# A two-layer graph network on one core: order of the setup, of one ring's coefficients, of the last tiles and of the result's store

### Which function is being tuned?

```python
def layer0(x, src, dst, W, b, gamma, beta):
    # self loops are added; norm = dinv[src] * dinv[dst]
    msg = (x @ W)[src] * norm[:, None]
    y = relu(segment_sum(msg, dst, N) + b)
    return gamma * (y - mean(y, 0)) * rsqrt(var(y, 0) + 1e-5) + beta

def layer1(h, src, dst, etype, norm, weight, w_comp, bias):
    # weight: 8 bases of 128 x 128; w_comp: 32 types x 8 bases
    msg = sum over b of (h[src] @ weight[b]) * w_comp[etype][:, b]
    return relu(segment_sum(msg * norm, dst, N) + bias)

x = layernorm(x + layer0(x, ...))
x = layernorm(x + layer1(x, ..., edge_weight1, ...))
```

### What does the change do?

In the setup VectorE makes the scaled rows and their three parts first, and keys, tables and the packed window starts after them. The first product of layer 1 waits for the evicted degree rows only as far as its bank needs. The coefficients of ring 1 are formed right behind ring 0's first pick, ahead of ring 0's first tiles. The last ring's second half goes through the bases in one step of eight tiles, instead of two of four, and its windows are added in one run. The result is stored by pairs of blocks, 12 transfers and two for the rest, instead of 26.

```diff
-    STEPS = RINGS + 2
+    STEPS = RINGS + 1
@@ SyncE
-            for h in range(HB):
-                if h % 4 < 2:
-                    sp.wait_ge(s_outr, h // 4 * 2 + h % 4 + 1)
-                else:
-                    sp.wait_ge(s_outrb, h // 4 * 2 + h % 4 - 1)
-                n = block_rows(h)
-                for r0, r1 in ((0, n // 16 * 16), (n // 16 * 16, n)):
-                    if r1 > r0:
-                        sp.dma_start(out[h * P + r0:h * P + r1, :], Y[r0:r1, h, :]).then_inc(s_out, 16)
-            sp.wait_ge(s_out, 16 * (HB + 1))
+            for q in range(HB // 4):
+                for made, h in ((s_outr, 4 * q), (s_outrb, 4 * q + 2)):
+                    sp.wait_ge(made, 2 * q + 2)
+                    sp.dma_start(out[h * P:(h + 2) * P, :].rearrange("(h p) f -> p h f", p=P),
+                                 Y[:, h:h + 2, :]).then_inc(s_out, 16)
+            sp.wait_ge(s_outr, HB // 2 + 1)
+            for r0, r1 in ((0, NTAIL // 16 * 16), (NTAIL // 16 * 16, NTAIL)):
+                sp.dma_start(out[(HB - 1) * P + r0:(HB - 1) * P + r1, :], Y[r0:r1, HB - 1, :]).then_inc(s_out, 16)
+            sp.wait_ge(s_out, 16 * (HB // 2 + 2))
@@ TensorE
-            pe.wait_ge(s_dbc, QH)
             for q in range(QH):
                 hs, cols = four(q)
+                if q < 4:
+                    pe.wait_ge(s_dbc, min(q + 5, QH))
                 if q < BOTH:
                     pe.wait_ge(s_zadd, n_pass * (2 * NB) + 4)
@@ TensorE
                 coefs(w * RINGS)
                 whole_pick(w, 0, 0)
+                pe.wait_ge(s_S, w * (2 * RINGS) + 4)
+                coefs(w * RINGS + 1)
                 tiles_of(w, 0, first)
                 sources(1, w * RINGS * 2 + 4)
                 whole_pick(w, 0, 1)
                 tiles_of(w, 0, second)
-                coefs(w * RINGS + 1)
                 whole_pick(w, 1, 0)
@@ TensorE
-                for q in second:
-                    tiles_of(w, RINGS - 1, range(q, q + 1))
-                    through_bases(w, RINGS - 1, RINGS - 2 + q, range(q, q + 1), 3 - q)
+                tiles_of(w, RINGS - 1, second)
+                through_bases(w, RINGS - 1, RINGS - 1, second, 1)
@@ VectorE
             dve.wait_ge(s_edges, 4)
-            pair_starts().then_inc(s_two, 1)
-            done(v.tensor_scalar(int_a[:, :], src_i[:, 0:TILES], 127, None, ALU.bitwise_and))
-            done(v.tensor_copy(keylo[:, 1, :], int_a[:, :]))
-            done(v.tensor_scalar(int_a[:, :], src_i[:, 0:TILES], 7, None, ALU.logical_shift_right))
-            done(v.tensor_copy(src_hi[:, :], int_a[:, :]))
-            make_keys()
             dve.wait_ge(s_deg, 1)
             done(v.reciprocal(dinv[:, :], dinv[:, :]))
             dve.wait_ge(s_lx, 32)
...
                 v.tensor_tensor(Xp[2][:, hs, :], diff[:, hs, :], Xp[1][:, hs, :], ALU.subtract).then_inc(s_xs, 1)
+
+            done(v.tensor_scalar(int_a[:, :], src_i[:, 0:TILES], 127, None, ALU.bitwise_and))
+            done(v.tensor_copy(keylo[:, 1, :], int_a[:, :]))
+            done(v.tensor_scalar(int_a[:, :], src_i[:, 0:TILES], 7, None, ALU.logical_shift_right))
+            done(v.tensor_copy(src_hi[:, :], int_a[:, :]))
+            make_keys()
+            pair_starts().then_inc(s_two, 1)
 
             dve.sem_inc(s_zadd, 4)
             dve.sem_inc(s_oh, OHS)
@@ VectorE
-                n = min(HALF, len(tiles))
-                for j0 in range(tiles.start, tiles.stop, n):
-                    at += starts(i * RING + j0, n)
+                for j0 in range(tiles.start, tiles.stop, HALF):
+                    at += starts(i * RING + j0, HALF)
@@ VectorE
-                add_tiles(w, RINGS - 1, RINGS, range(HALF, HALF + QUAD), 1)
-                add_tiles(w, RINGS - 1, RINGS + 1, range(HALF + QUAD, RING), 0)
+                add_tiles(w, RINGS - 1, RINGS, range(HALF, RING), 1)
```

### What does the profiler show before the change?

One profiled execution on the slowest core, in us unless ns is written; L12 is line 12 of the kernel. 1 busy time (PEld: TensorE's weight loads), 2 busy tenths in 40 slices (PEclk: granted clock), 3 DMA queues, 4 the chain that ended last, 5 costly groups with the idle time before them and its releaser, 6 DMA issues.

```text
span 754.5 us, 17139 instructions
## 1 busy us (share of the span) xinstructions
PE 624.2 (83%) x5034; PEld 497.8 (66%) x5034; DVE 580.1 (77%) x1861; ACT 267.3 (35%) x623; POOL 513.9 (68%) x591
## 2 busy tenths in 40 slices
PE   3178999999986189899999999988988999999781
PEld 1146999889973056676777666666666677767581
DVE  7997999999847978877777777777777677777336
ACT  2285777777715732112211212112112221111203
POOL 2017777777786466777777777777777777777742
PEclk9999999999998579999999999999999999999955
DMA  6042222222210222222222222222222222221202
GB/s 166 0 146 80 76 78 78 78 77 76 80 46 0 89 74 59 69 66 66 71 75 66 66 66 66 68 68 66 66 66 66 66 76 70 67 67 52 67 19 86
DMA packets 37284, 52.56 MB, mean 70 GB/s; under 512 B 11107, under 2 KB 25066, under 8 KB 37258
## 3 DMA queue, kind: packets, MB, share of 16 engines
q0 software_dynamic: 17792, 36.47, 17.2%
q1 hardware_dynamic: 16676, 13.60, 6.1%
q10 hardware_dynamic: 2790, 2.20, 1.1%
HBM read 46.62 MB, written 5.60 MB: 69 GB/s over the span
## 4 chain that ended last, share of the span: by engine, by line
POOL 33%; issue 21%; DVE 21%; PE 10%; DMA 9%; ACT 2%; DVEq 2%; POOLq 1%; ACTq 1%; SPq 0%
POOL keys_room L557 30%; DMA keys_room<-x_dram,idx 7%; DVE keys_room L1130 6%; POOL late L467 3%; DVE oh_src L1129 3%; PE ring_ps L947 2%; DVE sum L1151 2%; PE z_ps L961 2%; PE misc L915 2%; DVE Y L1151 1%; PE z_ps L812 1%; DMA late<-xs_dram,idx 1%; DVE stats L1273 1%; DMA Xs<-in_src_dram 1%; PE ring_ps L858 1%
## 5 line engine op out<-in xcount | busy, mean ns | idle before, releaser
L557 POOL DMA_INDIRECT keys_room<-x_dram,idx x364 | 345.8, 950 | 119.4 <-issue 107.7
L915 PE MATMUL misc<-Xparts,sum 128*128 128x384 bf16 x1300 | 230.4, 329 | 3.4 <-DVE keys_room L1300 3.3
L1291 DVE TENSOR_TENSOR sum<-misc,node_id 128x3200 bf16<-128x3200 f32 x53 | 184.7, 3486 | 14.6 <-PE misc L903 14.5
L915 PEld LDWEIGHTS misc<-Xparts,sum 128*128 128x128 bf16 x1300 | 128.6, 100 | 78.0 <-DVE keys_room L1300 4.5
L727 ACT COPY late<-ring_ps 128x384 f32<-128x384 f32 x104 | 49.5, 478 | 324.7 <-PE ring_ps L947 324.7
L947 PE MATMUL ring_ps<-room,keys_room 128*128 128x96 f32 x832 | 128.4, 283 | 40.7 <-DMA keys_room<-x_dram,idx 40.6
L947 PEld LDWEIGHTS ring_ps<-room,keys_room 128*128 128x128 f32 x832 | 114.3, 193 | 58.9 <-DMA keys_room<-x_dram,idx 52.7
L812 PE MATMUL z_ps<-room,Xparts 128*128 128x216 bf16 x1200 | 151.9, 257 | 0.3 <-ACT room L646 0.3
L467 POOL DMA_INDIRECT late<-xs_dram,idx x128 | 122.3, 956 | 37.6 <-issue 33.9
L646 ACT CAST room<-ring_ps 128x300 bf16<-128x300 f32 x288 | 113.5, 411 | 36.7 <-PE ring_ps L803 25.7
L1355 DVE TENSOR_TENSOR late<-late,z_ps 128x12 f32 x416 | 69.7, 168 | 65.0 <-PE z_ps L961 11.3
(11 more groups left out here) (184 smaller groups left out, 470.8 us busy)
## 6 DMA issues: line engine op xcount, KB each, us to landing
types<-in_edge_type_dram SPq DMA_DIRECT2D x111, 64.0 KB
keys_room<-x_dram,idx POOLq DMA_INDIRECT x364, 2.5
late<-xs_dram,idx POOLq DMA_INDIRECT x128
x_dram<-Xs SPq DMA_DIRECT2D x6, 256.0 KB
out_dram<-Y SPq DMA_DIRECT2D x24, 64.0 KB
xs_dram<-Xparts SPq DMA_DIRECT2D x1, 1248.0 KB
xs_dram<-Xparts SPq DMA_DIRECT2D x1, 1056.0 KB
W<-in_L_gnn_weight_dram ACTq DMA_DIRECT2D x1, 512.0 KB, 5.8
```

The source lines that it names most:

```text
L557: g.indirect_dma_start(G[:, q, :], None, x1_dram[:, :], bass.IndirectOffsetOnAxis(ap=idx[:, b, j:j + 1], axis=0)).then_inc(s_g[q], 16)
L915: last = t.matmul(misc[0][:, 0:3 * D], oh_pick[:, n, h, :], Xparts[:, h, :, :].rearrange("p c f -> p (c f)"), start=(h == 0), stop=(h == H ...
L1291: v.tensor_tensor(oh_pick[:, n, :, :], misc[1][:, n * P:(n + 1) * P].unsqueeze(1).to_broadcast([P, HB, P]), node_id[:, :].unsqueeze(2).to_ ...
```

### What were the times without the change?

| | |
|---|---|
| median of 3 executions | 755.0 us (752.93 to 758.01) |
| profiled execution, its span | 756.32 us, 754.5 us |
| busy: TensorE, VectorE, ScalarE, GpSimd | 83%, 77%, 35%, 68% |
| GpSimd's indirect DMAs | 128 (layer 1) at 956 ns, 364 (layer 2) at 950 ns, 0.30 us between two |
| keys and tables on VectorE, in setup | 26.07 to 31.98 us |
| scaled rows and their splitting on VectorE | 32.24 to 42.94 us |
| first and 18th one-hot pair of layer 1 | 43.14 us, about 49.8 us |
| first gather of layer 1 | 54.47 us |
| TensorE's waits for gathers of layer 1, from 44 to 90 us | 3.2 us in 5 |
| `dbc` matmuls; last eviction of them; first product with W0 | 220.17 to 226.78; 227.35; 227.59 us |
| first product's eviction on VectorE | 229.71 us, after the merges that end at 229.09 us |
| last gather issued; last tile's addition ends | 720.81 us; 734.0 us |
| last normalised block | 749.35 us |

### What did the forecast say?

GpSimd's row gathers, one per 1.25 us almost without a gap, were taken as the bound. Savings of 2.6 + 0.6 + 3.4 + 2.7 + 2.7 = 12.0 us gave 743.0 from 755.0, stated as 743.5, range 739.5 to 748.0.

### Did it help?

The kernel now needs 1.2% less time.

The changed kernel takes 745.6 us (745.06 to 746.82), beside 753.96 us (752.91 to 758.01) for the kernel before: a ratio of 0.9879, 95% interval 0.985 to 0.9909. The two medians differ by 8.4 us; the ratio, which rests on means, stands for 9.1 us, with 6.9 to 11.3 us as its interval. The profiled execution has a span of 743.6 us, 10.9 us less than the 754.5 us of before. That difference is no measure of the gain: the profiled execution of before took 756.32 us, 2.4 us above the median of its kernel, and that of the changed kernel 745.47 us, which is its median.

A forecast was written before the change was run, and what follows sets the result against it.

The forecast's parts named there:

- Setup: Start of layer 1: the rows' store begins near 35.8 instead of 41.30, first gather near 51.9, 2.6 us saved.
- waits for VectorE there: Layer 1, where VectorE is as full as GpSimd: shares of the predicted gain may be lost in such waits.
- TensorE's waits for gathers: Start of layer 1: TensorE's 3.2 us of waits for the first gathers shrink like GpSimd's wait.
- Between the layers: Between layers 1 and 2: the first product need not wait for the degree rows' last two evictions, 0.6 us.
- Ring 1's coefficients: Layer 2's first rings: coefficients behind the first pick remove 4.7 us of GpSimd's 4.98 us idle; 3.4 us stay.
- the give-back: Ahead of ring 2: indices still come at 298.89 us, GpSimd ready at 297.8, so 1.1 us returns as a wait.
- Tail: Behind the last gather: one 3.65 us pass through the bases goes, 2.7 us saved.
- its 731.3: Tail: landing near 724, eviction 0.5, a pass 3.7 and eight additions 2.3 give 731.3 instead of 734.0.
- Store: End of program: with 14 issues instead of 26 the last falls near 750.3, 2.7 us saved.

### Why the prediction's range held while one of its terms failed

The prediction was 743.5 us, from 739.5 to 748.0, with 0.86 for faster by over 1%. The kernel takes 745.6 us against 753.96, a ratio of 0.9879, whose interval ends at 0.9909, just short of 1%. The direction and the range held; the gain is 8.4 us by the medians and 9.1 by the ratio where 11.5 were forecast. One term of the forecast's sum, 2.7 us for the store, was worth nothing, and the range was wide enough to take that in.

The main cause of the gain is that GpSimd, whose row gathers follow one another every 1.25 us with nearly no gap and so set the pace of both layers, starts its first run 3.1 us earlier and loses 3 us less at the start of its second, and that the tail behind its last gather has one pass of 16 matmuls less. The effects, one by one:

| | predicted, us | measured, us | how it was measured |
|---|---|---|---|
| rows stored ahead of tables and keys | 2.6 | 2.3 | from an early cast on VectorE to layer 1's last gather, 194.80 and 192.53 us; put back alone: ratio 0.9914 |
| first product not behind all `dbc` evictions | 0.6 | 0.5 | from layer 1's last gather to layer 2's first, 44.99 and 44.53 us; from traces alone |
| ring 1's coefficients earlier | 3.4 | 2.9 | from layer 2's first to its last gather, 460.17 and 457.29 us; put back alone: ratio 0.9923 |
| last eight tiles as one | 2.7 | 2.4 | from the last gather to the first transposition at the same clock, 13.37 and 10.96 us; put back alone: ratio 0.9904 |
| store by block pairs | 2.7 | 0.0 | from the first normalised block to the end, 14.06 us with either; put back alone: ratio 0.9874 |
| sum | 12.0 | 8.1 | |

The sum of the measured terms, 8.1 us, agrees with the 8.4 us of the medians and with the interval of the ratio (6.9 to 11.3 us); each term is a difference of single executions, so no closer agreement means anything. Where a part was put back alone, its ratio less 0.9879 gives 0.35% (2.6 us), 0.44% (3.3 us), 0.25% (1.9 us) and nothing, in the order of the table. The intervals of these ratios reach 0.2 to 0.3% to either side, and so a difference of two is uncertain by as much as most of these values: the times alone show none of the parts firmly, and the distances give the sizes.

**Setup: right in its reason, and near in its figure because two misses cancel.** The forecast was that the store of the scaled rows lands earlier, that GpSimd then waits only for one-hots that start 0.9 us later, and that 2.6 us are saved. GpSimd had waited until 53.51 us for that store. With the store issued at 35.47 instead of 41.30 us it waits only for VectorE's one-hots, and its first gather comes at 50.86 instead of 54.47 us; with the old order put back alone it came at 54.01 us. On a count from the early cast on VectorE, which leaves out that the input stage of this execution was 0.5 us quicker by itself, the first gather is 3.1 us earlier and the one-hots start only 0.2 us later, not 0.9. Of the 3.1 us, 0.9 us were lost again inside layer 1: its 128 gathers took 162.04 us from first to last instead of 161.18, and 161.24 with the old order put back, while the six traces with the new order have 162.0 to 162.8 us. So the last gather is 2.3 us earlier (1.5 to 2.5 us over these six). The loss lies in the gathers themselves: the rows of all 128 add up to 123.3 us instead of 122.5, with five of 1.13 or 1.14 us that the kernel before does not have, and the idle time between them is the same (36.8 and 36.7 us). The forecast had feared waits for VectorE there; they did not grow. Why some gathers take longer was not tried. TensorE's waits for gathers between 44 and 90 us fell from 3.2 us to 0.5, as forecast, but from 90 us to the end of the layer they rose from 2.6 us to 4.3.

**Between the layers: near, from traces alone.** The forecast was 0.6 us, as the first product need not wait for the last two evictions of the degree rows. TensorE's wait of 0.81 us ahead of that product is gone. At layer 2's first gather 0.5 us of it are left, and 0.1 to 0.5 us in the four traces with the new wait and a granted clock under 1.00 between the layers. No run put the wait back alone.

**Ring 1's coefficients: right, with the give-back foreseen but too small.** The forecast was that coefficients formed earlier take away GpSimd's stop ahead of ring 1, 4.7 us, and that 1.1 us come back ahead of ring 2. ScalarE's evictions of ring 0 stood behind one-hots that waited for these coefficients. GpSimd's idle time of 4.98 us ahead of ring 1 is gone, and a stop of 1.88 us stands ahead of ring 2, of which 0.3 us is the usual gap: 1.6 us came back. The forecast compared the start of ScalarE's copy of the indices (298.89 us) with the time at which GpSimd would be ready (297.8 us), but the gather follows the start of that copy by another 0.97 us (295.23 and 296.20 us after the change). Counted from layer 2's first gather, TensorE released the indices 0.45 us earlier than assumed, which took back half of that miss. The forecast's own terms, 4.7 less 1.1, give 3.6 us and not the 3.4 that it carried on. With the coefficients put back alone GpSimd stood 4.74 us again, and its 364 gathers took 459.79 us from first to last instead of 457.29.

**Tail: right at the clock of before.** The forecast was one pass through the bases less, 3.65 us, for a longer run of additions behind the other: 2.7 us. The pass that went took 3.65 us, and about 1.2 us of that came back as additions, which are now eight in a row behind the last pass (2.27 us) instead of four (1.07 us). In three executions with the merged step at a granted clock of 0.50 it was 10.96 us from the last gather to the first transposition, and with two steps 13.26 and 13.37. The forecast's terms behind the landing near 724 us, 0.5, 3.7 and 2.3, add up to 730.5 and not to its 731.3. In the run with the old store put back the last eviction starts 4.24 us after the last gather's issue, 1.0 us more than the 3.2 us up to that landing. With this the terms give 731.5, so the 731.3 was nearly right though its terms were not. The profiled execution of the changed kernel shows 8.95 us, because its last pass ran at a granted clock of 1.00.

**Store: wrong.** The step that failed is that SyncE's issues alone end the program, so that halving them brings the end 2.7 us nearer to the last block. Its arithmetic of the issues held roughly: the last one ended 1.65 us after the last block (0.95 predicted) instead of 3.8 us. But a second chain ended at the same time before the change, and this is what the prediction left out. GpSimd normalises half of the blocks, the last of them until 748.93 us, and its closing drain starts at 747.7 us and takes 6.57 us: it ended at 754.3 us, where SyncE was through at 754.2. After the change SyncE is through at 741.2 us and the drain ends at 743.4. With the old store put back alone the distance from first normalised block to end stayed at 14.06 us. With GpSimd's last six blocks given to VectorE it became 12.33 us with the new store and 14.04 us with the old: the store by pairs is worth 1.7 us, but only once the drain is out of the way. The rows of that drain were in the trace of before; the row of SyncE's store, read alone, hid them.

The Trainium skill, in "VectorE: DVE Perf Modes", section "The DRAIN you can't avoid", speaks of drains in a profile that belong to the start and end of a program, some 12 ns on every engine. SyncE's closing drain, 7 ns, is of that order; GpSimd's, 6.27 to 6.58 us in eight executions, is not, nor are VectorE's and ScalarE's (0.20 to 0.22 and 0.53 to 0.75 us). Here the measurement decides: a closing drain is looked up in the trace, not assumed to be nothing.

### What carries over to other kernels?

When an end is to be shortened, list everything that ends within a microsecond of the last transfer, each engine's closing drain included, and shorten all of them together; here one alone gave nothing. A row that shows an engine with hardly a gap between equal instructions is the pace, and a stop at its start is carried to the end one for one, up to the point where the next wait takes over, here 1.6 of 4.7 us. To size a part of a change, measure the distance between two events around it rather than the span, because the rest of the program moves by more than the part is worth, and compare such distances at the same granted clock.

### What did the runs show of the hardware?

GpSimd's drain at the end of the program lasts 6.57 to 6.58 us where its last work is six blocks in a row, and 6.27 us where it is two. With either it ended 5.3 us after GpSimd's last block. SyncE's lasts 7 ns, VectorE's 0.20 to 0.22 and ScalarE's 0.53 to 0.75 us. Why it is so long was not tried.

The granted clock of TensorE after the last gather differs between executions of the same code. With the merged step, the last pass of 16 fp32 matmuls took 3.73 us in three runs (0.50 granted), 2.02 us in two (1.00) and 3.32 us in one (0.57), that is 0.23 against 0.13 us for one matmul, with the same kind of wait ahead of it. Between the layers, the 50 matmuls that spread the degrees took 6.61 us before and 6.65 us in the changed kernel, both at 0.86, and 6.68 to 7.01 us in three of the other runs, but 5.76 us in the remaining three, at 1.00. In those three the way from layer 1's last gather to layer 2's first was 42.5 us twice and 43.0 us once, instead of 44.5 to 45.0, a swing as large as most parts of this change.

A pair of blocks costs SyncE hardly more to issue than one block: 0.47 us at the median against 0.43.
